# A five-layer graph network: place reads, keys, dense add and spreads of layer 0 in another order, edge attributes split by VectorE

## The chip, the cores and the metric

One core of a Trainium2 chip runs the whole program. The metric is device time in microseconds. The kernel before took 4790.86 us (median of 3 runs, 4787.79 to 4794.45). Engines are named as the profile names them: PE (TensorE, with PEld for its weight loads), DVE (VectorE), ACT (ScalarE), POOL (GpSimd) and SP (SyncE, which here only issues DMAs). A "q" behind an engine's name is its sequencer: register work, waits and DMA issues.

## The reference

A graph of 12500 nodes with 64 features and 200000 edges, sorted by destination, with 16 attributes each. Three graph convolutions, then a layer norm with a residual, then two GCN convolutions and a second layer norm:

```python
def conv(h, W, b):                       # three times, relu after the first two
    m = jnp.concatenate([h[dst], h[src], edge_attr], axis=1) @ W + b
    return jax.ops.segment_sum(m, dst, num_segments=n_nodes)
x = _layernorm(x + L0(x))
def _gcn_conv(x, W, b, src, dst, norm, n_nodes):   # twice, relu after the first
    h = x @ W
    msgs = h[src] * norm[:, None]
    return jax.ops.segment_sum(msgs, dst, num_segments=n_nodes) + b
x = _layernorm(x + L1(x))
```

Since the sums are linear, the kernel sums rows of h over each node's edges first and multiplies by the weights afterwards. The sums of the edge attributes (with a column of ones, which gives the degree) are the same for all layers and are made once, in layer 0.

## The kernel before, in words

Most source rows are summed through a matrix of edge counts. For the first 8960 nodes (20 batches of 448, `DENSE`) a matrix "source node by destination node" of small counts is built in layer 0, stored to DRAM, and used by all five layers: PE multiplies the node features (`parts`, each float32 as three bfloat16 parts: two of them, the high ones, in `chunk_high`, the low one in `chunk_low`) by the counts. The remaining edges are gathered row by row by POOL with indirect DMAs and summed through one-hot matrices.

Layer 0 is a list of 150 positions, written out in program order on every engine. In each of the first 140, one window of the matrix is built out of 16 bins. For a bin DVE writes two one-hot matrices into a slot of `ring`, which has six slots (lines 1324 and 1326, `hot_bin`); PE multiplies them into one half of a pair of banks (line 1590, `sum_bin`); ACT copies each finished pair to `counts` as 8-bit floats (line 849, `evict`), eight evictions a position; SP stores the window. From position 10 on PE also works through one chunk of 14 blocks of an earlier batch's matrix: its `chunk_high` products (line 1598) are interleaved with the bins 0 to 13, its `chunk_low` products (line 1629) come behind bin 15. A batch takes seven positions, at whose end DVE adds the dense sums to `sums_own` (lines 1345 and 1347, `add_dense`).

The edges are cut into 196 groups of 1024, called units here. Of these 138 only need their edge attributes summed (edge units, one a position, positions 0 to 137); 58 also have gathered rows (loose units, positions 4, 6, 8, 10, 13 and so on). For each unit, in this order: SP loads the attributes; ACT spreads them (line 710, which also leaves their upper 16 bits readable as bfloat16); POOL makes the two lower parts in two dependent subtractions (lines 667 and 669, `split_edges`); DVE writes a one-hot of the destinations (line 1138, `hot_group`); PE sums (line 1427, for loose units lines 1433 and 1438 too); DVE reads the place of the group in the table of nodes into a register (line 1073, `group_place`) and adds the sums there (line 1064, for loose units lines 1068 and 1070 too). The edge unit of position t+1 gets its one-hot in position t.

Every seventh position (`TURN_AT`: 4, 11, 18, ...) the keys of the next batch, gathered by POOL, are turned by a PE transpose into a pair of banks in the middle of the order of bins (`PAIRS`, `PAIR_OF`), copied out by DVE (line 1301) and decoded in seven further steps, each waiting for the one before (lines 1303 to 1314).

Within a position DVE's order is: dense add (if a batch has ended), bins 0 to 3, keys (if any), bins 4 to 7, adds of the last loose and of this edge unit, one-hot of this position's loose unit, bins 8 to 11, one-hot of the next edge unit, bins 12 to 15, stages. PE's order is: transpose of keys, edge sums, the 16 bins with the chunk's high products, the loose unit's products, the low products, stages. ("Stages" are the steps of finished batches: degree, convolution, turning of the result. They start every few positions.) ACT's: stages, evictions 0 and 1, spread of this position's loose unit, evictions 2 to 4, spread of the next edge unit, evictions 5 to 7.

The waits that matter here: a bin on DVE waits until PE has used the bin six before (`bin_done`); PE waits for both halves of the bin (`bin_hot`) and for the eviction of the pair two before (`evicted`); the dense add waits for the low products (`counts_used`), and the next batch's first high product for the dense add (`dense_added`). A wait for one semaphore is part of the waiting instruction; of several, all but one are instructions of their own (line 320 in the profile).

Of the kernel before, what the change touches and what calls it, by code (L numbers as in the profile page):

```python
# [20 lines left out]
def bass_gnn_resnorm(nc, x, src, dst, edge_attr, W, b, out):  # L21
# [124 lines left out]
    PAIRS = []  # L146
    TURN_AT = {CHUNKS * d - 3: d for d in range(1, DENSE)}
    PAIRS.append(("keys", 0))
    for t in range(BUILT):
        if t in TURN_AT:  # L150
            PAIRS.append(("keys", TURN_AT[t]))
        PAIRS.extend(("bins", t * PER_WINDOW // 2 + i) for i in range(PER_WINDOW // 2))
    PAIR_OF = {use: u for u, use in enumerate(PAIRS)}

    with ExitStack() as ctx:
# [461 lines left out]
        def _(pool):  # L617
# [42 lines left out]
            with pool.If(is_uneven < 1):  # L660
                pool.wait_ge(S["x_stored"], 16 * CHUNKS)

                def split_edges(u):

                    high, mid, low = (edge_f[:, u % 2, :, at:at + ED] for at in PART_AT)
                    pool.wait_ge(S["edge_spread"], u + 1)
                    pool.tensor_tensor(mid, high, edge_high[:, u % 2, :, 0:ED], ALU.subtract).then_inc(S["edge_rest"], 1)  # L667
                    pool.wait_ge(S["edge_rest"], u + 1)
                    pool.tensor_tensor(low, mid, edge_high[:, u % 2, :, PART_AT[1]:PART_AT[1] + ED], ALU.subtract
                                       ).then_inc(S["edge_split"], 1)  # L670

# [12 lines left out]
                for t in range(-1, first_plan.span):  # L684
                    for of, at in ((LOOSE_UNIT_AT, t), (EDGE_UNIT_AT, t + 1)):
                        if at in of:
                            split_edges(of[at])
# [15 lines left out]
        def _(act):  # L703
# [134 lines left out]
            with act.If(is_uneven < 1):  # L838
                spread = spread_edges(S["summed"])

                def evict(number):

                    w, i = divmod(number, PER_WINDOW // 2)
                    use = PAIR_OF["bins", number]
# [4 lines left out]
                    act.copy(to[:, :, :, i, :],  # L849
                             pair_bank[use % 2][:, :, 0:COLUMNS].rearrange("p i (b c) -> p i b c", c=SPAN),  # L850
# [11 lines left out]
                for t in range(first_plan.span):  # L862
# [28 lines left out]
        def _(dve):  # L891
# [194 lines left out]
            def add_unit(u):  # L1086
# [201 lines left out]
            with dve.If(is_uneven < 1):  # L1288
# [45 lines left out]
                def unit(u):  # L1334
                    hot_group(S["summed"], u, UNITS[u][1], u % 2)
# [388 lines left out]
```

## Time and profile before

| | us |
|---|---|
| median of 3 runs | 4790.86 |
| lowest, highest | 4787.79, 4794.45 |
| profiled execution | 4795.04 |
| span of its instructions | 4793.4 |
| PE busy in the span | 4273.5 (89%) |
| DVE busy | 2623.7 (55%) |
| ACT busy | 1300.0 (27%) |
| POOL busy | 2756.9 (58%) |

The rows below come from the profiled execution. Busy time is the union of an engine's instructions; "idle before" is the engine's idle time just ahead of the instructions of a group, with what ended it; "issue" means that the profile shows nothing the engine waited for. Starts are microseconds from the beginning of the span. An instruction's duration reaches to its last write, and the next on the same engine can start a little before that.

### The profile page before, as it was taken

The numbers are of one execution on the slowest core, as the hardware profiler recorded it, in microseconds if no ns is written. First come the engines' busy times: TensorE is split into PE (matmuls) and PEld (weight loads), VectorE is DVE, ScalarE is ACT, GpSimd is POOL, SyncE is SP. The second block draws the span as 40 slices with busy tenths as digits, with TensorE's granted clock in tenths as the row PEclk, the third lists the DMA queues.
The fourth block names the chain that finished last, engine by engine and source line by source line (L and its number), as shares of the span: only waits on it lengthen the run. The fifth ranks groups of instructions, "written<-read, shape, count | busy, mean of one in ns | idle before, by whom it ended". The sixth has DMA issues, their size and how long they took to land.

```text
span 4793.4 us, 78228 instructions
## 1 busy us (share of the span) xinstructions
PE 4273.5 (89%) x29751; PEld 2085.6 (44%) x29752; DVE 2623.7 (55%) x6899; ACT 1300.0 (27%) x2063; POOL 2756.9 (58%) x2740
## 2 busy tenths in 40 slices
PE   1478878778788889999999999999999999999998
PEld 0233333333333334555554445554455555555554
DVE  5688888888888882222221455555344433344444
ACT  1655555555555552000100111111011111000001
POOL 0354455445454540777774677764577774766764
PEclk7689999999999999999999999999999999999999
DMA  5344545445454557666678666667767768766664
GB/s 62 96 160 152 162 159 168 151 155 162 160 162 157 162 159 219 203 198 201 191 204 228 195 187 195 191 193 202 213 199 206 209 196 234 203 186 193 192 188 135
DMA packets 943556, 861.49 MB, mean 180 GB/s; under 512 B 235004, under 2 KB 887336, under 8 KB 943081
## 3 DMA queue, kind: packets, MB, share of 16 engines
q1 hardware_dynamic: 828552, 727.56, 50.1%
q0 software_dynamic: 74880, 115.33, 9.6%
q10 hardware_dynamic: 39746, 13.52, 1.5%
q8 instruction: 242, 3.96, 0.4%
q14 instruction: 136, 1.11, 0.1%
HBM read 715.92 MB, written 140.26 MB: 179 GB/s over the span
## 4 chain that ended last, share of the span: by engine, by line
PE 68%; DVE 22%; issue 3%; POOL 2%; DVEq 2%; DMA 1%; ACT 1%; SPq 1%; ACTq 0%; POOLq 0%
PE dense_sum L1598 16%; PE pair L1598 15%; PE dense_sum L1629 11%; PE pair L1629 8%; DVE work L1326 6%; DVE work L1324 6%; DVE onehot L1138 5%; PE pair L1590 3%; POOL row_parts L628 2%; PE window L1433 2%; PE conv L1515 2%; DVEq L1073 2%; PE window L1427 1%; PE side L1500 1%; PE conv L1518 1%
## 5 line engine op out<-in xcount | busy, mean ns | idle before, releaser
L1598 PE MATMUL dense_sum<-counts,parts 128*128 128x448 fp8e4 x5880 | 1462.4, 353 | 9.2 <-DMA counts<-matrix 5.9
L628 POOL DMA_INDIRECT row_parts<-table_a,index_all x928 | 960.4, 1035 | 531.3 <-issue 292.3
L628 POOL DMA_INDIRECT row_parts<-table_b,index_all x928 | 963.2, 1038 | 499.6 <-issue 368.9
L1590 PE MATMUL pair<-work 128*128 128x392 bf16 x2240 | 745.0, 340 | 328.2 <-DVE work L1326 275.9
L849 ACT CAST counts<-pair 128x784 fp8e4<-128x784 f32 x1120 | 881.7, 814 | 539.5 <-PE pair L1590 529.2
L1598 PE MATMUL pair<-counts,parts 128*128 128x448 fp8e4 x3920 | 789.9, 353 | 0.0
L1598 PEld LDWEIGHTS dense_sum<-counts,parts 128*128 128x128 bf16 x5880 | 553.3, 98 | 478.5 <-issue 93.7
L1326 DVE TENSOR_SCALAR work<-iota_x,work 128x392 bf16<-128x392 f16 x2240 | 706.5, 315 | 0.0
L1324 DVE TENSOR_SCALAR work<-count,work 128x128 bf16<-128x128 bf16 x2240 | 607.4, 271 | 106.4 <-PE pair L1590 103.6
L1629 PE MATMUL dense_sum<-counts,parts 128*64 128x448 fp8e4 x5880 | 639.7, 357 | 0.0
L676 POOL DMA_INDIRECT row_parts<-table_x,index_all x464 | 550.6, 1187 | 127.1 <-issue 122.6
L1590 PEld LDWEIGHTS pair<-work 128*128 128x128 bf16 x2240 | 214.2, 97 | 845.4 <-ACT counts L849 469.4
L1598 PEld LDWEIGHTS pair<-counts,parts 128*128 128x128 bf16 x3920 | 363.1, 98 | 405.5 <-issue 90.9
L667 POOL TENSOR_TENSOR edge_held<-edge_held 128x128 f32<-128x128 f32 x196 | 149.5, 763 | 656.5 <-ACT edge_held L710 655.9
L1138 DVE TENSOR_TENSOR onehot<-count,near 128x1024 bf16<-128x1024 bf16 x428 | 518.2, 1211 | 0.7
L1629 PE MATMUL pair<-counts,parts 128*64 128x448 fp8e4 x3920 | 424.2, 356 | 0.0
L1068 DVE TENSOR_TENSOR sums_own<-window,sums_own 64x128 f32 x174 | 48.7, 280 | 661.2 <-PE window L1438 440.6
L1629 PEld LDWEIGHTS dense_sum<-counts,parts 128*64 128x64 bf16 x5880 | 298.2, 110 | 257.3 <-issue 81.7
L1197 DVE RECIPROCAL work<-work 128x448 f32<-128x448 f32 x84 | 247.6, 2949 | 124.3 <-ACT work L728 124.0
L1068 DVE TENSOR_TENSOR sums_own<-pair,sums_own 64x128 f32 x116 | 32.8, 283 | 494.9 <-PE pair L1438 410.0
L1629 PEld LDWEIGHTS pair<-counts,parts 128*64 128x64 bf16 x3920 | 198.0, 109 | 179.0 <-issue 60.8
L1210 DVE RECIPROCAL work<-work 128x448 f32<-128x448 f32 x56 | 165.1, 2948 | 74.2 <-ACT work L762 73.7
(206 smaller groups left out, 2854.4 us busy)
## 6 DMA issues: line engine op xcount, KB each, us to landing
counts<-matrix SPq DMA_DIRECT2D x700, 784.0 KB
matrix<-counts SPq DMA_DIRECT2D x140, 784.0 KB, 3.9
row_parts<-table_a,index_all POOLq DMA_INDIRECT x928
row_parts<-table_b,index_all POOLq DMA_INDIRECT x928
edge_in<-in_edge_attr_dram SPq DMA_DIRECT2D x195, 64.0 KB
table_a<-turned_parts SPq DMA_DIRECT2D x56, 168.0 KB
table_b<-turned_parts SPq DMA_DIRECT2D x56, 168.0 KB
row_parts<-table_x,index_all POOLq DMA_INDIRECT x464
```

The lines of the kernel that those rows point to most:

```text
L628: pool.indirect_dma_start(out=row_parts[:, k, j, :], out_offset=None, in_=tables[layer], in_offset=bass.IndirectOffsetOnAxis(ap=of_tile(j) ...
L667: pool.tensor_tensor(mid, high, edge_high[:, u % 2, :, 0:ED], ALU.subtract).then_inc(S["edge_rest"], 1)
L676: pool.indirect_dma_start(out=row_parts[:, i % 2, j, :], out_offset=None, in_=tables[0], in_offset=bass.IndirectOffsetOnAxis(ap=index_all[ ...
L849: act.copy(to[:, :, :, i, :], pair_bank[use % 2][:, :, 0:COLUMNS].rearrange("p i (b c) -> p i b c", c=SPAN), saturate=False).then_inc(S["e ...
L1138: dve.tensor_tensor(onehot[:, k, :, :], each(count_16[:, :]), spread(of_group(near, g)), ALU.is_equal).then_inc(S["onehot_ready"], 1)
L1197: dve.reciprocal(dinv[:, k, :], d_stage[:, k, :]).then_inc(S["dinv_ready"], 1)
L1210: dve.reciprocal(d_stage[:, k, :], q_stage[:, k, :]).then_inc(S["rstd_ready"], 1)
L1324: dve.tensor_scalar(ring[:, slot, 0:P], count_16[:, :], lane_f[d % 2][:, b:b + 1], None, ALU.is_equal).then_inc(S["bin_hot"], 1)
L1326: dve.tensor_scalar(ring[:, slot, P:P + COLUMNS], iota_x[:, :], x_f[d % 2][:, b:b + 1], None, ALU.is_equal).then_inc(S["bin_hot"], 1)
L1590: pe.matmul(pair_bank[use % 2][:, number % 2, 0:COLUMNS], ring[:, slot, 0:P], ring[:, slot, P:P + COLUMNS], start=True, stop=True).then_in ...
L1598: pe.matmul(dense_of(layer, batch), parts[:, c * CHUNK + i, 0:2 * D], counts_of(slot, i), start=first, stop=False)
L1629: ins = pe.matmul(dense_of(layer, batch)[column, :, :], parts[:, c * CHUNK + i, 2 * D:3 * D], counts_of(slot, i), start=False, stop=q == p ...
```

## The change

Five things are moved in layer 0, and one goes to another engine; the computed values are the same.

- The two subtractions of each unit's attributes are done by DVE right behind the unit's one-hot (`split_edges` of DVE, which the other branch of the kernel already had), no longer by POOL, which only issues gathers.
- The place of a unit is read behind the one-hot and split of the next edge unit, ahead of bins 12 to 15, and kept for the add.
- The dense add stands behind bins 0 to 3.
- The keys are turned into free columns of another bank, so that the bins' pairs simply alternate; the copy out of that bank stands behind the adds (`take_keys`), the decoding behind bin 15.
- Both spreads of a position stand behind evictions 0 and 1.
- On PE the wait for a chunk's counts and its high products start with bin 2, not bin 0; two waits for the keys' copy are added, and the one for the last edge unit's add stands first.

```diff
@@ POOL @@
-                def split_edges(u):
-                    high, mid, low = (edge_f[:, u % 2, :, at:at + ED] for at in PART_AT)
-                    pool.wait_ge(S["edge_spread"], u + 1)
-                    pool.tensor_tensor(mid, high, edge_high[:, u % 2, :, 0:ED], ALU.subtract).then_inc(S["edge_rest"], 1)
-                    pool.wait_ge(S["edge_rest"], u + 1)
-                    pool.tensor_tensor(low, mid, edge_high[:, u % 2, :, PART_AT[1]:PART_AT[1] + ED], ALU.subtract
-                                       ).then_inc(S["edge_split"], 1)
...
                 for t in range(-1, first_plan.span):
-                    for of, at in ((LOOSE_UNIT_AT, t), (EDGE_UNIT_AT, t + 1)):
-                        if at in of:
-                            split_edges(of[at])
@@ ACT @@
                         for i in range(2):
                             evict(t * PER_WINDOW // 2 + i)
-                    if t in LOOSE_UNIT_AT:
-                        spread(LOOSE_UNIT_AT[t], LOOSE_UNIT_AT[t] % 2)
+                    for of, at in ((LOOSE_UNIT_AT, t), (EDGE_UNIT_AT, t + 1)):
+                        if at in of:
+                            spread(of[at], of[at] % 2)
                     if t < BUILT:
-                        for i in range(2, 5):
-                            evict(t * PER_WINDOW // 2 + i)
-                    if t + 1 in EDGE_UNIT_AT:
-                        spread(EDGE_UNIT_AT[t + 1], EDGE_UNIT_AT[t + 1] % 2)
-                    if t < BUILT:
-                        for i in range(5, 8):
+                        for i in range(2, 8):
                             evict(t * PER_WINDOW // 2 + i)
@@ DVE @@
-            def add_unit(u):
+            def add_unit(u, at):
 
                 held = ADDS_AFTER[u - 1] if u else 0
                 dve.wait_ge(S["summed"], u + 1)
                 reach(dve, S["added"], held)
-                at = group_place(UNITS[u][1])
...
-                def decode(d):
-
-                    turned_keys = pair_bank[PAIR_OF["keys", d] % 2][:, 0, 0:BINS]
+                def take_keys(d):
+
+                    turned_keys = low_bank[0][:, 3 * WINDOW:3 * WINDOW + BINS]
                     dve.wait_ge(S["key_turned"], d + 1)
                     dve.tensor_copy(key_i, turned_keys).then_inc(S["decoded"], 1)
+
+                def decode(d):
+
                     dve.wait_ge(S["decoded"], d + 1)
...
                 def unit(u):
                     hot_group(S["summed"], u, UNITS[u][1], u % 2)
+                    split_edges(u, u % 2)
...
                 for t in range(first_plan.span):
+                    four_bins(t, 0)
                     adds_at(0, t, added)
-                    four_bins(t, 0)
-                    if t in TURN_AT:
-                        decode(TURN_AT[t])
                     four_bins(t, 1)
                     for of, at in ((LOOSE_UNIT_AT, t - 1), (EDGE_UNIT_AT, t)):
                         if at in of:
-                            add_unit(of[at])
+                            add_unit(of[at], places.pop(of[at]))
                             added = ADDS_AFTER[of[at]]
+                    if t in TURN_AT:
+                        take_keys(TURN_AT[t])
                     if t in LOOSE_UNIT_AT:
                         unit(LOOSE_UNIT_AT[t])
                     four_bins(t, 2)
                     if t + 1 in EDGE_UNIT_AT:
                         unit(EDGE_UNIT_AT[t + 1])
+                    for of, at in ((LOOSE_UNIT_AT, t), (EDGE_UNIT_AT, t + 1)):
+                        if at in of:
+                            places[of[at]] = group_place(UNITS[of[at]][1])
                     four_bins(t, 3)
+                    if t in TURN_AT:
+                        decode(TURN_AT[t])
                     steps_at(stages(EVEN, 0), first_plan, t)
@@ PE @@
                     if number % 2 == 0:
-                        pair_free(use)
+                        reach(pe, S["evicted"], pair - 1)
...
                     has_chunk = first_plan.chunk_at[t] is not None
+                    reach(pe, S["decoded"], 1 + sum(1 for at in TURN_AT if at < t))
+                    if t - 1 in EDGE_UNIT_AT:
+                        reach(pe, S["added"], ADDS_AFTER[EDGE_UNIT_AT[t - 1]])
...
-                    if has_chunk:
-                        chunk_ready(0, t)
                     for i in range(PER_WINDOW):
                         if t < BUILT:
                             sum_bin(t, i)
-                        if has_chunk and i < CHUNK:
-                            chunk_high(0, t, i)
+                        if has_chunk and i == PER_WINDOW - CHUNK:
+                            chunk_ready(0, t)
+                        if has_chunk and i >= PER_WINDOW - CHUNK:
+                            chunk_high(0, t, i - (PER_WINDOW - CHUNK))
...
+                        pe.wait_ge(S["decoded"], 1 + sum(1 for at in TURN_AT if at <= t))
                         pe.wait_ge(S["onehot_ready"], loose + 1)
```

DVE's `split_edges`, as it stands in both kernels:

```python
def split_edges(u, k):
    high, mid, low = (edge_f[:, k, :, at:at + ED] for at in PART_AT)
    reach(dve, S["edge_spread"], u + 1)
    dve.tensor_tensor(mid, high, edge_high[:, k, :, 0:ED], ALU.subtract).then_inc(S["edge_rest"], 1)
    reach(dve, S["edge_rest"], u + 1)
    dve.tensor_tensor(low, mid, edge_high[:, k, :, PART_AT[1]:PART_AT[1] + ED], ALU.subtract).then_inc(S["edge_split"], 1)
```

## Rows read from the trace of the kernel before

**Rows 1.** The page: DVE's busy share in 40 equal slices, in tenths.

```profile
DVE  5688888888888882222221455555344433344444
```

**Rows 2.** Two stretches: busy us (instructions) of PE, PEld, DVE, ACT, POOL; clock, DMA.

```profile
170.00:1820.00 1650.00, 1309.57 (x8611) 579.60 (x8612) 1369.32 (x5257) 951.63 (x1433) 825.38 (x869) 0.97 0.48 156
1900.00:4790.00 2890.00, 2867.97 (x20543) 1455.62 (x20544) 1166.40 (x1474) 286.63 (x562) 1923.62 (x1856) 1.00 0.69 198
```

**Rows 3.** Groups by line, 160 to 1830 us: busy us, mean ns, idle before.

```profile
L1590 PE MATMUL pair<-work 128*128 128x392 bf16 x2240 | 745.0, 340 | 328.2 <-DVE work L1326 275.9 <-ACT counts L849 48.5
L1326 DVE TENSOR_SCALAR work<-iota_x,work 128x392 bf16<-128x392 f16 x2240 | 706.5, 315 | 0.0
L1324 DVE TENSOR_SCALAR work<-count,work 128x128 bf16<-128x128 bf16 x2240 | 607.4, 271 | 106.4 <-PE pair L1590 103.6
...
L1138 DVE TENSOR_TENSOR onehot<-count,near 128x1024 bf16<-128x1024 bf16 x196 | 237.3, 1211 | 0.0
...
L1064 DVE TENSOR_TENSOR edge_resid<-window,edge_resid 49x128 f32 x196 | 55.4, 283 | 96.7 <-issue 50.8 <-DVE sums_own L1070 45.1
...
L1345 DVE TENSOR_TENSOR sums_own<-dense_sum,sums_own 64x448 f32<-64x448 f32 x18 | 11.1, 616 | 30.0 <-PE dense_sum L1629 30.0
...
L1301 DVE CAST work<-pair 128x112 int32<-128x112 f32 x20 | 5.5, 274 | 53.9 <-PE pair L1579 39.1 <-issue 14.8
```

**Rows 4.** Waits, 160 to 1830 us: total us, times, longest us.

```profile
DVE work L1324 <- PE pair L1590: 103.6, 75, 3.1
...
DVE work L1301 <- PE pair L1579: 39.1, 18, 2.8
...
PE window L1427 <- issue: 10.8, 6, 2.8
```

**Rows 5.** The chain that ended last, around 1021 us: start, us, what.

```profile
1020.82 0.28 DVE sums_own L1068
...
1021.12 0.30 DVE sums_own L1070
...
1021.52 0.31 DVEq L1073
...
1022.24 0.28 DVE edge_resid L1064
```

**Rows 6.** DVE in order of time, 1007 to 1034 us: start, us, engine, line.

```profile
1007.12 0.26 DVE L1324 TENSOR_SCALAR work<-count,work 128x128 bf16<-128x128 bf16 x1 [1.28 <-PE pair L1590]
...
1007.52 0.25 DVE L1324 TENSOR_SCALAR work<-count,work 128x128 bf16<-128x128 bf16 x1
...
1008.27 0.28 DVE L1064 TENSOR_TENSOR edge_resid<-window,edge_resid 49x128 f32 x1 [0.26 <-issue]
1008.47 1.21 DVE L1138 TENSOR_TENSOR onehot<-count,near 128x1024 bf16<-128x1024 bf16 x1
...
1033.57 0.28 DVE L1064 TENSOR_TENSOR edge_resid<-window,edge_resid 49x128 f32 x1
```

**Rows 7.** The place read, 1007 to 1009 us: duration ns, first and last start.

```profile
L1073 DVEq TENSOR_LOAD <-h_stage x1: 299/299/299, 1007.6 to 1007.6; - x1
```

**Rows 8.** The place read, 1031 to 1034 us.

```profile
L1073 DVEq TENSOR_LOAD <-h_stage x1: 302/302/302, 1031.7 to 1031.7; - x1
```

**Rows 9.** DVE and POOL in order of time, 1024 to 1026.5 us.

```profile
1024.02 1.21 DVE L1138 TENSOR_TENSOR onehot<-count,near 128x1024 bf16<-128x1024 bf16 x1
...
1024.87 0.63 POOL L667 TENSOR_TENSOR edge_held<-edge_held 128x128 f32<-128x128 f32 x1 [9.61 <-ACT edge_held L710]
1025.16 0.39 DVE L1324 TENSOR_SCALAR work<-count,work 128x128 bf16<-128x128 bf16 x1
...
1026.24 0.24 DVE L1324 TENSOR_SCALAR work<-count,work 128x128 bf16<-128x128 bf16 x1
```

**Rows 10.** The chain that ended last, at 1026 us.

```profile
1026.25 0.19 PE dense_sum L1598
```

**Rows 11.** ACT in order of time, at 1009 us.

```profile
1008.89 0.31 ACT L710 COPY edge_held<-edge_in 128x128 f32<-128x128 f32 x1
```

More of the change, by code:

```diff
@@ L144, in trail @@
         return max(PLANS[layer].start.values()) + STORE_STEP[layer] + 3 - PLANS[layer].span
-    PAIRS = []
     TURN_AT = {CHUNKS * d - 3: d for d in range(1, DENSE)}
-    PAIRS.append(("keys", 0))
-    for t in range(BUILT):
-        if t in TURN_AT:
-            PAIRS.append(("keys", TURN_AT[t]))
-        PAIRS.extend(("bins", t * PER_WINDOW // 2 + i) for i in range(PER_WINDOW // 2))
-    PAIR_OF = {use: u for u, use in enumerate(PAIRS)}
     with ExitStack() as ctx:
@@ L843, in evict @@
                     w, i = divmod(number, PER_WINDOW // 2)
-                    use = PAIR_OF["bins", number]
                     to = counts[:, 2 + w % 2, :].rearrange("p (b g i c) -> p i b g c", b=BLOCKS, i=2, c=SPAN)
@@ L849, in evict @@
                     act.copy(to[:, :, :, i, :],
-                             pair_bank[use % 2][:, :, 0:COLUMNS].rearrange("p i (b c) -> p i b c", c=SPAN),
+                             pair_bank[number % 2][:, :, 0:COLUMNS].rearrange("p i (b c) -> p i b c", c=SPAN),
                              saturate=False).then_inc(S["evicted"], 1)
@@ L1355, in _ @@
                 added = 0
+                places = {}
+                take_keys(0)
                 decode(0)
                 unit(0)
+                places[0] = group_place(UNITS[0][1])
                 for t in range(first_plan.span):
+                    four_bins(t, 0)
                     adds_at(0, t, added)
-                    four_bins(t, 0)
-                    if t in TURN_AT:
-                        decode(TURN_AT[t])
                     four_bins(t, 1)
@@ L1564, in _ @@
             with pe.If(is_uneven < 1):
-                def pair_free(use):
-                    if use > 1:
-                        what, number = PAIRS[use - 2]
-                        if what == "bins":
-                            pe.wait_ge(S["evicted"], number + 1)
-                        else:
-                            pe.wait_ge(S["decoded"], number + 1)
                 def turn_keys(d):
-                    use = PAIR_OF["keys", d]
                     pe.wait_ge(S["key_landed"], 16 * (d + 1))
-                    pair_free(use)
-                    pe.transpose(pair_bank[use % 2][:, 0, 0:BINS], key_tile[:, :], ident[0:BINS, 0:BINS]
+                    pe.transpose(low_bank[0][:, 3 * WINDOW:3 * WINDOW + BINS], key_tile[:, :], ident[0:BINS, 0:BINS]
                                  ).then_inc(S["key_turned"], 1)
@@ L1584, in sum_bin @@
                     number = t * PER_WINDOW + i
-                    use = PAIR_OF["bins", number // 2]
+                    pair = number // 2
                     slot = number % RING
                     if number % 2 == 0:
-                        pair_free(use)
+                        reach(pe, S["evicted"], pair - 1)
                     pe.wait_ge(S["bin_hot"], 2 * number + 2)
-                    pe.matmul(pair_bank[use % 2][:, number % 2, 0:COLUMNS], ring[:, slot, 0:P],
+                    pe.matmul(pair_bank[pair % 2][:, number % 2, 0:COLUMNS], ring[:, slot, 0:P],
                               ring[:, slot, P:P + COLUMNS], start=True, stop=True).then_inc(S["bin_done"], 1)
@@ L1642, in first_position @@
                         pe.wait_ge(S["edge_split"], u + 1)
-                        if t - 1 in EDGE_UNIT_AT:
-                            reach(pe, S["added"], ADDS_AFTER[EDGE_UNIT_AT[t - 1]])
                         edge_sums(window[0], u % 2, onehot[:, u % 2, :, :], 2 * WINDOW).then_inc(S["summed"], 1)
-                    if has_chunk:
-                        chunk_ready(0, t)
                     for i in range(PER_WINDOW):
```

## The prediction

> **What bounds the kernel now.** The page first. VectorE (DVE) is the busiest engine in the first third of the span and falls back afterwards [rows 1]; that third is layer 0, the only layer the diff touches; in the other four PE is busy 2868 of 2890 us [rows 2], and nothing there changes. Its 140 building positions lie between 170 and 1820 us, 1650 us or 11.8 us each, with DVE busy for 1369 us, TensorE (PE) 1310, ScalarE (ACT) 952, GpSimd (POOL) 825 [rows 2]. None is full, so the waits matter. The groups of instructions [rows 3] divide DVE's 281 us of idle time: ahead of L1324 (first half of a bin) 106.4, ahead of L1064 (the add of a unit's edge sums) 96.7, ahead of L1301 (taking the turned keys) 53.9, ahead of L1345 (dense add) 30.0.
>
> How the waits hang together: the ring has six slots, so DVE runs six bins ahead of PE. At a position's end PE has the low products, perhaps a loose unit, the stages and the next edge sums; DVE fills six bins meanwhile and then waits for bin 0 of the new position (75 waits, 103.6 us, 1.4 us each [rows 4]). From there DVE makes the remaining ten bins, the adds and the one-hots, the ring drains during each one-hot, and PE ends bin 15 right behind DVE. So this loop closes once per position: DVE from bin 6 to bin 15, then PE's end work. A microsecond added to DVE between bin 6 and bin 15 lengthens the position, whether or not DVE waits elsewhere; one moved to between bin 15 and bin 6 goes into the 1.4 us wait. That is how I price each move. There are 138 edge units and 58 loose ones, 196 in all; 58 positions have both, 80 only the edge unit.
>
> **The splits come to DVE.** Two subtractions per unit, 128 float32 columns each, the second waiting for the first. Rows before show no such DVE instruction. Nearest is L1064, a two-input add over 128 columns: 0.283 us [rows 3], the next instruction starting 0.20 after it (1008.27 to 1008.47 [rows 6]). A dependent pair of that kind is spaced 0.30 (1020.82 to 1021.12 [rows 5]). Per unit 0.30 + 0.20 = 0.50, rounded up to 0.51 for the strided operands: 196 x 0.51 = +100 us. From below 0.40 (both spaced 0.20): +78. From above 0.63 (both at 0.283 + 0.03, nothing overlapped): +123. It lies after the one-hot, inside bins 6 to 15, so nothing covers it. I take +100.
>
> **GpSimd's subtractions go.** The first bin after a one-hot takes 0.39 us when GpSimd's subtraction runs beside it, 0.24 otherwise (1025.16 against 1026.24, with L667 from 1024.87 [rows 9]). Over the group: mean 271 ns against some 245 undisturbed, 26 ns x 2240 = 58 us [rows 3]. Bounds 0 (the gathers delay as much instead) and -69 (all above 240 ns); I take -55. The Trainium skill (SBUF — State Buffer, Who interferes with whom) says the same of the fast modes, but adds that a VectorE instruction with two SBUF inputs contends with a GpSimd instruction that reads SBUF; by that the new subtractions could be held up by gathers, and the sum be some 29 us higher (the third rival). PE also waited for a late split in six places, 10.8 us [rows 4]; those end: -8.
>
> **The place reads.** Before, each is read just ahead of its add: the 96.7 us ahead of L1064. After, the read follows the edge unit's second subtraction. A read blocks DVE's sequencer: from its start to the start of the instruction behind it 0.72 us (1021.52 to 1022.24 [rows 5]), 0.1 of it address arithmetic that stays with the add. When can the sequencer run ahead? At 1031.7 it reads while DVE still has bins queued, and the add at 1033.57 has nothing to wait for [rows 6, 8]. But where a bin waits for PE, the read starts only once that bin has started (read 1007.6 [rows 7], bin 1007.52, add 1008.27 [rows 6]). So an unmet wait stops the sequencer, and everything behind it. The second subtraction always has an unmet wait, on the first. The read then starts beside it and outlasts its 0.20 by some 0.50; a second read adds 0.62. 80 x 0.50 + 58 x 1.12 = 105 us. The adds lose their 96.7, except about 0.2 us of address work behind each loose add (58 x 0.2 = 12). Net 105 + 12 - 97 = +20. Bounds: -85 (all hidden) and +50 (reads at their longest more often; not likely with DVE idle beside them).
>
> **Dense add behind the first four bins.** DVE idles 30.0 us ahead of L1345 in 18 places, 1.7 each [rows 3]; four bins, 0.40 each (1007.12 to 1007.52 [rows 6]), fill 1.6 of it. PE can run bins 0 to 2 before it needs the cleared bank, since the wait for the chunk now stands behind them. -1.5 x 18 = -27; bounds 0 and -30.
>
> **Keys.** The wait for the turned keys, 39.1 us in 18 places, 2.2 each [rows 4], goes. The take (0.27) stands behind the adds, when the keys are long there. But the ring's wait at bin 6, absent in these positions, comes back: 1.4, rather 1.6 here since most turn positions follow a loose unit, and 0.3 for the transpose (a bin's product, L1590, is 0.34 [rows 3]): 1.9. The decode, seven dependent steps of about L1301's length or 1.9 us, comes behind bin 15 and takes up what the next position would have waited, some 0.6 here. -2.2 + 1.9 - 0.6 = -0.9, less a little for own_term, which the convolution of a turn position then awaits: 19 x -0.8 = -15. Bounds 0 and -40.
>
> **PE's order.** The high products shift by two bins, so the last stands alone behind bin 15 ahead of the low products: +0.19 (1026.25 [rows 10]) in the 130 positions with a chunk, where DVE waits for PE at the end: 75 + 18 + 18 of them, 85%: +21. Bounds 0 and +25. The counts loads gain slack that nothing used. New waits on decoded and added at a position's start are met half a position earlier: nothing.
>
> **Spreads, SP, POOL.** An edge spread moves ahead of three evictions. That delays eviction 2 by 0.3 us, while PE is six bins behind and DVE next looks at it eight bins later: nothing. The edge split is thereby never late. The loose spread keeps its place; at 1008.89 + 0.31 it ended 0.48 ahead of its one-hot's end (1008.47 + 1.21) [rows 6, 11], which now comes up to 0.5 earlier: nothing, just. POOL's gathers lose a wait for ACT and may start earlier; they still wait for the buffer. SP's loads wait for the spread of two units before, which is not later.
>
> **Sum.** 100 - 55 - 8 + 20 - 27 - 15 + 21 = +36 us, say +35, on the profiled execution's 4795.0: 4830. That execution is 4.2 above the median of the runs, 4790.9, so 4826 in their terms.
>
> **Rivals.** *Reads hidden.* The sequencer might go on to the read while the second subtraction waits in the engine's queue; then 105 us vanish: 4826 - 105 = 4721. For it: the read at 1031.7 ran some eight instructions ahead. Against: the read at 1007.6 held behind a waiting bin. The Trainium skill (Advanced Engine Details and Errata, Sequencer Loop) describes engine instructions as pushed into a queue where they wait, other work being read meanwhile; the 1007.6 row does not agree. Chance 0.10.
> *PE takes the bound.* If bin 6's wait is PE's own limit, DVE's extra middle work (100 - 55 + 20 = 65) comes out of the 103.6 us of waits: 4761, faster. It decides if PE, not DVE's last bin, sets when the low products start. For it: PE is busy 1310 of 1650. Against: PE idles 275.9 us for DVE's bins, L1590 behind L1326 [rows 3]. Chance 0.17.
> *Splits dearer.* 0.63 each (+23), spreads late at the loose units (0.4 x 58 = +23), and gathers holding up a subtraction of each unit by the 0.15 that a bin lost (x 196 = +29): up to 4901, typically 4880. Chance 0.13.
> *Nothing seen.* The gains of dense add, keys and contention at their upper bounds (another 42 us) cancel the cost: 4784. Chance 0.13.
>
> **Numbers.** The forecast, 4826 with its own range 4800 to 4860, has 0.47. Faster by over 0.2% (below 4781, about what a measurement of this kernel can tell from no change): 0.10 + 0.17 + 0.01 = 0.28. Within: 0.13 + 0.02 = 0.15. Slower: 0.57. For 8 in 10 the range takes in the PE rival and most of the dear one, leaving out the hidden reads: 4750 to 4882.
>
> **What would show it.** Right: two DVE subtractions per unit of some 0.28 us; idle time of 0.4 and 1.0 us ahead of bin 12, ended by nothing but the sequencer; none ahead of L1064 and the take; L1324's mean near 245 ns; about 1.3 us ahead of bin 6 still. Wrong: no idle time ahead of bin 12; bin 6's waits shrunk by what was added; subtractions over 0.35 us; or the position's length shorter than 11.8 us.

## The result and the profile after

The changed kernel is slower: 4914.56 us median of four runs (4908.62 to 4919.96) against 4792.65 (4787.79 to 4795.09) of the kernel before, a ratio of 1.0255 with a 95% interval of 1.0238 to 1.0273. The forecast was 4826, with 4882 as its upper end. It had the sign, and it was 89 us short of the time: +35 was said, +122 was measured. The profiled execution took 4908.62 us, with a mean granted TensorE clock of 0.958 of full speed; before, the mean was 0.978.

First where the time went. The position grew from 11.97 to 12.95 us in the mean over 125 building positions (14 to 138, from one start of PE's bin 0 to the next, in both traces). 0.98 x 125 = 122: the whole loss lies there. By kind, positions with a loose unit went from 12.75 to 14.86 us, those that end a batch, with the dense add behind them, fell from 11.44 to 10.84, those with turned keys from 13.54 to 13.11, and plain ones without a loose unit rose from 10.40 to 11.16.

The page of the changed kernel, DVE's busy share in 40 equal slices, in tenths:

```profile
DVE  5687877777878777122222245545444444354544
```

It answers to [rows 1]. DVE is no fuller in layer 0 than before, rather emptier (7 where 8 stood), and layer 0 reaches into one slice more. So DVE had more to do and was yet idle for longer.

The groups by line, 160 to 1950 us (busy us, mean ns, idle before):

```profile
L1304 DVE TENSOR_SCALAR work<-iota_x,work 128x392 bf16<-128x392 f16 x2240 | 716.0, 320 | 0.1
L1302 DVE TENSOR_SCALAR work<-count,work 128x128 bf16<-128x128 bf16 x2240 | 560.7, 250 | 306.3 <-PE pair L1566 215.3 <-issue 88.1
L1113 DVE TENSOR_TENSOR onehot<-count,near 128x1024 bf16<-128x1024 bf16 x196 | 237.0, 1209 | 0.0
L1122 DVE TENSOR_TENSOR edge_held<-edge_held 128x128 f32<-128x128 f32 x196 | 57.2, 292 | 6.8
L1040 DVE TENSOR_TENSOR edge_resid<-window,edge_resid 49x128 f32 x196 | 54.6, 279 | 13.4 <-DVE sums_own L1046 10.9 <-issue 1.4
L1120 DVE TENSOR_TENSOR edge_held<-edge_held 128x128 f32<-128x128 f32 x196 | 54.2, 277 | 0.0
...
L1324 DVE TENSOR_TENSOR sums_own<-dense_sum,sums_own 64x448 f32<-64x448 f32 x18 | 11.1, 616 | 15.0 <-PE dense_sum L1605 14.9
```

Against [rows 3]: the two new subtractions, L1120 and L1122, take 277 and 292 ns. The idle time ahead of the add (now L1040) fell from 96.7 to 13.4 us, that ahead of the dense add (L1324) from 30.0 to 15.0. The first half of a bin, now L1302, is shorter, 250 ns instead of 271, and yet the idle time ahead of it went from 106.4 to 306.3 us. The waits of the same stretch say when (total us, times, longest us):

```profile
DVE work L1302 <- PE pair L1566: 215.3, 107, 4.6
DVE work L1302 <- issue: 88.1, 138, 1.3
```

The second row is the one the forecast spoke of: idle time that nothing but the sequencer ends, ahead of bin 12, from the place reads. 79.4 us of it lie in the 125 positions, 0.64 each: 0.37 where only the edge unit's place is read and 1.01 where there are two reads, against the 0.4 and 1.0 of the forecast. The first row is the wait of bin 6 for PE. It was 103.6 us in 75 waits [rows 4], and should have stayed at about 1.3 us each; it is 2.0 us each in 107 waits. PE has become late at the end of a position. One position shows why. DVE in order of time, 999 to 1039 us of the changed kernel:

```profile
999.74 1.22 DVE L1113 TENSOR_TENSOR onehot<-count,near 128x1024 bf16<-128x1024 bf16 x1
1000.88 0.28 DVE L1120 TENSOR_TENSOR edge_held<-edge_held 128x128 f32<-128x128 f32 x1
1001.20 0.29 DVE L1122 TENSOR_TENSOR edge_held<-edge_held 128x128 f32<-128x128 f32 x1
...
1002.47 0.25 DVE L1302 TENSOR_SCALAR work<-count,work 128x128 bf16<-128x128 bf16 x1 [0.98 <-issue]
...
1009.76 0.34 DVE L1302 TENSOR_SCALAR work<-count,work 128x128 bf16<-128x128 bf16 x1 [2.94 <-PE pair L1566]
...
1038.65 0.25 DVE L1302 TENSOR_SCALAR work<-count,work 128x128 bf16<-128x128 bf16 x1 [4.21 <-PE pair L1566]
```

The place reads of 1000 to 1003 us (duration ns; first and last start):

```profile
L1049 DVEq TENSOR_LOAD <-h_stage x2: 302/303/304, 1001.2 to 1001.8; - x2
```

The reads start beside the second subtraction, at 1001.2, not in the long one-hot ahead of it, and hold bin 12 up until 1002.47. Since the one-hot began, DVE has made no bin for PE. PE in order of time over the same place (start, us; idle before in brackets):

```profile
999.74 0.35 PE L1574 MATMUL dense_sum<-counts,parts 128*128 128x448 fp8e4 x1
...
1000.10 0.35 PE L1574 MATMUL dense_sum<-counts,parts 128*128 128x448 fp8e4 x1
1003.10 0.48 PE L1566 MATMUL pair<-work 128*128 128x392 bf16 x1 [2.65 <-DVE work L1304]
1003.38 0.58 PE L1574 MATMUL dense_sum<-counts,parts 128*128 128x448 fp8e4 x1
...
1005.15 0.53 PE L1566 MATMUL pair<-work 128*128 128x392 bf16 x1
1005.48 0.58 PE L1574 MATMUL dense_sum<-counts,parts 128*128 128x448 fp8e4 x1
1005.85 0.68 PE L1420 MATMUL window<-onehot,row_parts 128*128 128x128 bf16 x8
1006.46 1.52 PE L1605 MATMUL dense_sum<-counts,parts 128*64 128x448 fp8e4 x14
```

And the stretches of that place (length; busy us of PE, PEld, DVE, ACT, POOL; granted clock, DMA):

```profile
1003.00:1006.00 3.00, 2.90 (x10) 1.30 (x11) 3.00 (x16) 1.09 (x2) 0.00 (x0) 0.50 0.00 0
1006.00:1009.00 3.00, 3.00 (x43) 2.17 (x41) 0.82 (x5) 0.83 (x2) 0.00 (x0) 1.00 0.60 234
```

PE idles 2.65 us, and when bin 12 comes the granted clock is 0.50: the lower of TensorE's two levels, 1.2 instead of 2.4 GHz. A high product takes 0.58 us instead of the 0.35 it took at 1000.10, a bin's product 0.53 where [rows 3] had 0.34. In the next 3 us, in which PE works without a break, the clock is back at 1.00. One bin with its high product takes 0.36 us at full clock (999.74 to 1000.10) and 0.70 here (1003.38 to 1005.48 is three of them). From bin 12 to the products behind the last high one 2.75 us pass here (1003.10 to 1005.85); in a kernel below whose clock stays up (the place read between the two subtractions) it is 1.50 (1026.26 to 1027.76 there). So some 1.3 us later comes everything that DVE then waits for: bin 6 waits 2.94 us here. Counted over layer 0 from 290 us on (ahead of that PE is just starting up), the clock stands at the lower level in 67 stretches (low stretches, below) of together 229 us; in the trace before there are 4, of 17 us. The Trainium skill (TensorE: Matmul & The Clock Gate, HAM oscillation — how this bites in real kernels) describes the same pattern in another kernel: bursts of products with idle time between them, each burst beginning throttled. The rows agree with it, 0.50 behind the idle time and 1.00 after some work. The forecast had no term for the clock. Since work at the lower level takes up to twice as long (0.70 against 0.36), up to half of the 229 us, 114, can be loss: an estimate from these rows, which the next runs put to the test.

### The profile page after: what moved, and what is told of

It is laid out like the page before. It is cut to its first block, busy times and chain, and to the rows that moved or that the text cites. A ratio compares the mean times of both kernels' runs of the same rounds, so it can differ in the third digit from the quotient of the medians.

```text
span 4907.0 us, 78354 instructions
## 1 busy us (share of the span) xinstructions
PE 4319.4 (88%) x29751; PEld 2120.8 (43%) x29752; DVE 2678.0 (55%) x7291; ACT 1301.1 (27%) x2063; POOL 2463.0 (50%) x2348
## 4 chain that ended last, share of the span: by engine, by line
PE 73%; DVE 20%; issue 2%; DVEq 2%; DMA 1%; ACT 1%; SPq 1%; ACTq 0%; POOL 0%; POOLq 0%
PE dense_sum L1574 18%; PE pair L1574 15%; PE dense_sum L1605 13%; PE pair L1605 8%; DVE work L1304 5%; DVE onehot L1113 5%; DVE work L1302 4%; PE pair L1566 4%; PE window L1420 2%; PE window L1414 2%; PE conv L1502 2%; DVEq L1049 1%; PE side L1487 1%; DVE edge_held L1122 1%; PE conv L1505 1%
## 5 line engine op out<-in xcount | busy, mean ns | idle before, releaser
L1574 PE MATMUL dense_sum<-counts,parts 128*128 128x448 fp8e4 x5880 | 1504.7, 361 | 12.2 <-DVE sums_own L1326 7.8
L1566 PE MATMUL pair<-work 128*128 128x392 bf16 x2240 | 734.3, 353 | 404.8 <-DVE work L1304 366.3
L660 POOL DMA_INDIRECT row_parts<-table_x,index_all x464 | 515.8, 1112 | 835.1 <-PE window L1414 705.6
L1302 DVE TENSOR_SCALAR work<-count,work 128x128 bf16<-128x128 bf16 x2240 | 560.7, 250 | 306.3 <-PE pair L1566 215.3
L1605 PE MATMUL dense_sum<-counts,parts 128*64 128x448 fp8e4 x5880 | 667.1, 369 | 0.0
L1605 PEld LDWEIGHTS dense_sum<-counts,parts 128*64 128x64 bf16 x5880 | 307.7, 113 | 298.8 <-issue 134.8
L629 POOL DMA_INDIRECT work<-key_dram,cut_index x20 | 19.0, 948 | 494.2 <-PE window L1555 342.1
```

The source lines that it names most:

```text
L660: pool.indirect_dma_start(out=row_parts[:, i % 2, j, :], out_offset=None, in_=tables[0], in_offset=bass.IndirectOffsetOnAxis(ap=index_all[ ...
L1302: dve.tensor_scalar(ring[:, slot, 0:P], count_16[:, :], lane_f[d % 2][:, b:b + 1], None, ALU.is_equal).then_inc(S["bin_hot"], 1)
L1566: pe.matmul(pair_bank[pair % 2][:, number % 2, 0:COLUMNS], ring[:, slot, 0:P], ring[:, slot, P:P + COLUMNS], start=True, stop=True).then_i ...
L1574: pe.matmul(dense_of(layer, batch), parts[:, c * CHUNK + i, 0:2 * D], counts_of(slot, i), start=first, stop=False)
L1605: ins = pe.matmul(dense_of(layer, batch)[column, :, :], parts[:, c * CHUNK + i, 2 * D:3 * D], counts_of(slot, i), start=False, stop=q == p ...
```

## The experiments

Two theories stood: that the idle time ahead of bin 12 costs through TensorE's clock, and its rival, that it costs what it is long, the rest being splits, contention (DVE's bins held up by GpSimd's subtractions) and order that were priced wrong. Products added to fill PE's idle time write a place of a bank that nothing reads; all outputs are still computed.

**Filling PE's idle time, first try.** The changed kernel, with 20 products more ahead of bin 12 at each loose unit:

```
+ if i == 12 and t in LOOSE_UNIT_AT and t < BUILT:
+     for _ in range(20):
+         pe.matmul(low_bank[2][0:D, BATCH:512], count_16[:, 0:D], count_16[:, 0:D], start=True, stop=True)
```

> The changed kernel, with 20 small products (64 columns each, into columns that nothing reads) put into PE's order between bin 11 and bin 12 of every position with a loose unit; all other engines as they are. Clock theory: what went beyond the forecast is PE at half clock after its long idle time ahead of bin 12; kept busy there, its granted clock stays at 1.0, the 67 low stretches of layer 0 go to under 15, and 80 us come back: 4835. Rival, DVE's path alone: the position is longer because DVE has more to do between bin 6 and bin 15, and the clock is a by-product: 4915, or some 10 us more for the added products.

Measured: 4900.9 us, 1.0225 [1.0208, 1.0243] of the kernel before, mean clock 0.960. PE in order of time in this kernel:

```profile
1000.90 0.82 PE L1626 MATMUL conv<-count 128*64 128x64 bf16 x20
...
1003.62 0.33 PE L1566 MATMUL pair<-work 128*128 128x392 bf16 x1 [1.90 <-DVE work L1304]
...
1017.55 2.82 PE L1605 MATMUL dense_sum<-counts,parts 128*64 128x448 fp8e4 x14
```

Here the idle time left behind the products is 1.90 us, and elsewhere the low products still take 2.82 us, where the changed kernel's row above has 1.52. 59 low stretches are left of 67. The filling was too short, so this run decides nothing between the theories.

**Filling it properly.** The same with 80 products at each loose unit and 45 in every other position.

```
- if i == 12 and t in LOOSE_UNIT_AT and t < BUILT:
-     for _ in range(20):
+ if i == 12 and t < BUILT:
+     for _ in range(80 if t in LOOSE_UNIT_AT else 45):
```

> The changed kernel with more of the added products that nothing reads (80 between bin 11 and bin 12 in positions with a loose unit, 45 in the others), since the 20 of the run before took only 0.55 us of 2.7 and left 59 low stretches. Clock theory: with the idle time mostly filled the granted clock stays at 1.0, under 20 low stretches are left, and 80 us come back: 4835. DVE's path alone: 4915 or more.

Measured: 4832.59 us (4829.31 to 4836.74), 1.0090 [1.0073, 1.0107], mean clock 0.994. 300 to 1700 us of the changed kernel, then of this one:

```profile
300.00:1700.00 1400.00, 1078.35 (x6957) 492.04 (x6955) 1117.15 (x4405) 743.65 (x1124) 423.27 (x384) 0.93 0.46 148
```

```profile
300.00:1700.00 1400.00, 1274.65 (x14157) 709.07 (x14155) 1174.90 (x4630) 780.12 (x1182) 449.14 (x407) 1.00 0.50 157
```

Seven thousand products more, and in the same time DVE gets through 225 instructions more. Its groups by line, 160 to 1850 us:

```profile
L1302 DVE TENSOR_SCALAR work<-count,work 128x128 bf16<-128x128 bf16 x2217 | 556.6, 251 | 228.6 <-PE pair L1566 136.6 <-issue 88.0
...
L1326 DVE TENSOR_TENSOR sums_own<-dense_sum,sums_own 64x448 f32<-64x448 f32 x18 | 11.3, 626 | 0.6
```

The idle time from the reads is the same as in the changed kernel, 88.0 against 88.1; the waits of bin 6 fell from 215.3 to 136.6 (to 139.1 with the 23 bins that lie behind this view). So 4914.6 - 4832.6 = 82 us of the loss are the clock, as far as the control that follows shows. What is left, 4832.6, is within 7 us of the forecast's 4826, in part by luck, as the ladder below shows.

**Control: the same products on the kernel before**, 30 in every position ahead of bin 12.

```
+ if i == 12 and t < BUILT:
+     for _ in range(30):
```

> Control: the kernel before, with 30 such products in every position. Its trace has only 17 us at half clock after its first positions, so by the clock theory nothing is to be had: 4785 to 4800. If the added products help by something else than the clock, it gets faster by as much as the changed kernel did: 4710.

Measured: 4794.23 us, 0.9997 [0.9987, 1.0007]. The products by themselves bring nothing where the clock does not fall.

**The place reads back at the add**, in the changed kernel.

```
-def add_unit(u, at):
+def add_unit(u):
...
     reach(dve, S["added"], held)
+    at = group_place(UNITS[u][1])
```

> The changed kernel with the place reads back ahead of their adds; splits, keys, dense add, spreads and PE's order stay as changed. DVE's path alone: the reads cost 105 + 12 us behind the split and 97 at the add, so 20 us come back: 4895. Clock theory: PE's idle time ahead of bin 12 gets 0.5 to 1.1 us shorter, most low stretches go, and some 80 us come back on top: 4815.

Measured: 4795.02 us, 1.0006 [0.9996, 1.0015], mean clock 0.979, 2 low stretches of 7 us. The move of the reads alone cost 4914.6 - 4795.0 = 120 us, where the forecast said 20, and without it the rest of the change is worth nothing either way.

**The place read between the two subtractions**, so that its sequencer work lies ahead of the unmet wait instead of behind it.

```
     dve.tensor_tensor(mid, high, edge_high[:, k, :, 0:ED], ALU.subtract).then_inc(S["edge_rest"], 1)
+    between()      # places.update({u: group_place(UNITS[u][1])})
     reach(dve, S["edge_rest"], u + 1)
```

> The changed kernel with each unit's place read issued between its two subtractions, ahead of the wait of the second. If an unmet wait holds the sequencer, and nothing else does, the read now starts while the one-hot still runs and is hidden by it: 105 us by DVE's path alone, 4810; by the clock theory PE's idle time ahead of bin 12 falls to about 1.5 us, the clock stays up and another 80 us come back: 4730. If the read waits for DVE to be empty, nothing changes: 4915.

Measured: 4728.49 us (4724.54 to 4729.77), 0.9865 [0.9848, 0.9881], mean clock 0.986. DVE in order of time in this kernel:

```profile
1023.97 1.22 DVE L1113 TENSOR_TENSOR onehot<-count,near 128x1024 bf16<-128x1024 bf16 x1
1025.11 0.29 DVE L1120 TENSOR_TENSOR edge_held<-edge_held 128x128 f32<-128x128 f32 x1
1025.43 0.29 DVE L1123 TENSOR_TENSOR edge_held<-edge_held 128x128 f32<-128x128 f32 x1
1025.64 0.25 DVE L1303 TENSOR_SCALAR work<-count,work 128x128 bf16<-128x128 bf16 x1
```

The place reads of 1021 to 1028 us in this kernel (duration ns; first and last start):

```profile
L1049 DVEq TENSOR_LOAD <-h_stage x2: 301/306/311, 1021.6 to 1022.6; - x2
```

The second of them, which belongs to the unit of these rows, starts at 1022.6, ahead even of the one-hot. No idle time stands ahead of bin 12, and the whole group L1303 names PE alone as what ended its idle time, and the sequencer no longer:

```profile
L1303 DVE TENSOR_SCALAR work<-count,work 128x128 bf16<-128x128 bf16 x2240 | 568.6, 254 | 134.8 <-PE pair L1563 130.5
```

So here a read hides, but for some 5 us ahead of the second subtraction (its idle time is 11.4 us against 6.8), when no unmet wait stands ahead of it, and is exposed when one does. Against the kernel with the clock held up, 4832.6 - 4728.5 = 104 us is the price of exposure, 88 of them the idle time itself; the forecast had 105. The Trainium skill (Advanced Engine Details and Errata, Sequencer Loop) has engine instructions pushed into a queue, where they wait for their semaphores; by that the read would be hidden behind the second subtraction as well. These runs bear it out only for instructions whose wait is met.

**The splits back on GpSimd**, all else as changed.

```
 def unit(u):
     hot_group(S["summed"], u, UNITS[u][1], u % 2)
-    split_edges(u, u % 2)
...
+pool.wait_ge(S["edge_spread"], u + 1)
+pool.tensor_tensor(mid, high, edge_high[:, u % 2, :, 0:ED], ALU.subtract).then_inc(S["edge_rest"], 1)
+pool.wait_ge(S["edge_rest"], u + 1)
+pool.tensor_tensor(low, mid, edge_high[:, u % 2, :, PART_AT[1]:PART_AT[1] + ED], ALU.subtract).then_inc(S["edge_split"], 1)
```

> The changed kernel with the two subtractions of each unit back on GpSimd; reads, keys, dense add, spreads and PE's order stay as changed. DVE's path alone: 100 us of subtractions go and 55 us of delay by GpSimd come back: 4870. Clock theory: PE's idle time ahead of bin 12 of a loose position shrinks from about 2.5 to 2.0 us, which may or may not hold the clock: 4790 if it does, 4870 if not. The read has no unmet wait ahead of it then, so it starts during the one-hot and is hidden: by that another 100 us, 4690 to 4770.

Measured: 4696.36 us, 0.9798 [0.9781, 0.9815], mean clock 0.982. With the splits gone there is no unmet wait ahead of the reads, so they hide here too. Against the kernel with the read between the subtractions, the splits on DVE cost 4728.5 - 4696.4 = 32 us. The 140 building positions of the two, GpSimd's splits first:

```profile
171.00:1724.00 1553.00, 1301.25 (x8626) 574.68 (x8627) 1368.03 (x5271) 956.71 (x1437) 904.58 (x869) 0.97 0.52 167
```

```profile
171.00:1761.00 1590.00, 1259.55 (x8622) 575.22 (x8621) 1416.40 (x5655) 955.42 (x1438) 529.61 (x476) 0.98 0.51 163
```

**The dense add back ahead of the first four bins**, on the kernel with GpSimd's splits.

```
-    four_bins(t, 0)
     adds_at(0, t, added)
+    four_bins(t, 0)
```

> The splits back on GpSimd, and the dense add back ahead of bins 0 to 3. By the forecast its move is worth 1.5 us in each of 18 positions: 27 us slower than 4696, 4723. If PE's end work decides there anyway: 4696.

Measured: 4717.88 us (4711.37 to 4726.07), 0.9849 [0.9833, 0.9866], so the move is worth 21.5 us; the forecast had 27. The 18 dense adds of the building positions, first in this kernel (160 to 1740 us) and then with the move (160 to 1715):

```profile
L1335 DVE TENSOR_TENSOR sums_own<-dense_sum,sums_own 64x448 f32<-64x448 f32 x18 | 11.1, 617 | 33.9 <-PE dense_sum L1616 33.9
```

```profile
L1335 DVE TENSOR_TENSOR sums_own<-dense_sum,sums_own 64x448 f32<-64x448 f32 x18 | 11.1, 617 | 6.0 <-PE dense_sum L1616 5.9
```

28 us of idle time become 21.5 us of time.

**The kernel before with the reads alone moved behind the one-hot.**

```
-def add_unit(u):
+def add_unit(u, at):
...
     if t + 1 in EDGE_UNIT_AT:
         unit(EDGE_UNIT_AT[t + 1])
+    for of, at in ((LOOSE_UNIT_AT, t), (EDGE_UNIT_AT, t + 1)):
+        if at in of:
+            places[of[at]] = group_place(UNITS[of[at]][1])
```

> The kernel before with one part of the change alone: the place reads behind the one-hot of the next edge unit. GpSimd still splits, so nothing with an unmet wait stands ahead of the read. If that wait was what exposed it in the changed kernel, the read is hidden by the one-hot, and the 97 us ahead of the adds go but for 12: 4705. If the read costs as much there as in the changed kernel: 4810 or more.

Measured: 4719.34 us, 0.9847 [0.9831, 0.9863]. The very edit that cost 120 us in the changed kernel is worth 72 us here. The group of the add in this kernel, 160 to 1760 us, has 13.8 us of idle time left of 96.7 [rows 3], while bin 6's waits for PE grew from 103.6 [rows 4] to 142.4, which took back a part (the execution shown took 4734.9 us, the longest of the four):

```profile
L1064 DVE TENSOR_TENSOR edge_resid<-window,edge_resid 49x128 f32 x196 | 54.5, 278 | 13.8 <-DVE sums_own L1070 12.7
```

```profile
DVE work L1323 <- PE pair L1594: 142.4, 70, 8.1
```

**PE's order.** The high products go with bins 0 to 13 again, in the kernel with GpSimd's splits; a second kernel leaves the change's order and puts the last four high products right behind bin 11, into PE's idle time.

```
-if has_chunk and i >= PER_WINDOW - CHUNK:
-    chunk_high(0, t, i - (PER_WINDOW - CHUNK))
+if has_chunk and i < CHUNK:
+    chunk_high(0, t, i)
```

> The splits back on GpSimd, as in the kernel that took 4696, and PE's high products again with bins 0 to 13, so that none stands alone behind bin 15. By the forecast's term the lone product costs 0.19 us in most positions: 21 us come back, 4675. If it costs nothing (PE catches up before bin 15, or DVE is the bound anyway): 4696.

> The splits back on GpSimd, and the high products 10 to 13 right behind bin 11, where PE waits for the one-hot; bins 12 to 15 stand alone. By the forecast's term the lone product behind bin 15 is saved (4675), and PE's bins 12 to 15 each have 0.19 us less behind them, which matters only where PE trails there. If neither matters: 4696.

Measured: 4665.70 us (4660.76 to 4669.62), 0.9741 [0.9725, 0.9757], and 4667.09 us, 0.9752 [0.9736, 0.9768]. Either is worth some 30 us against the 4696.4, where the forecast put 21 on the order; the first, 2.6% faster than the kernel before, is the fastest version found, with the second too close to tell apart. In part this may be the clock again: from 290 us on the kernel with GpSimd's splits has 31 us of low stretches, the first of these two none. How much it is was not separated.

The same order with the splits on DVE and the read between them:

> The changed kernel with the reads between the two subtractions (4728) and PE's high products with bins 0 to 13: the lone product cost 31 us where GpSimd splits, so 4698 here. Against 4666 with GpSimd's splits at the same order this prices the splits on DVE with the clock out of the way: 32 us, where the forecast had 45.

Measured: 4724.26 us, 0.9858 [0.9842, 0.9875], only 4 us better than with the change's order, where 4698 was expected. Against 4665.7 the splits on DVE so cost 59 us with this order, and not 32. Its mean clock is lower, 0.977, and the reason looked like the clock once more, so it ran again with 40 added products in every position:

> The kernel that took 4724 (reads between the subtractions, high products with bins 0 to 13), with 40 added products that nothing reads between bin 11 and bin 12 of every position. There the move of the high products brought 4 us, where it brought 31 with GpSimd's splits; the trace has 106 us at half clock against 44 with the high products moved. Clock theory: kept busy, PE holds its clock and 20 us come back: 4704, the forecast's 21 us below 4728. If the lone product costs nothing with DVE's splits: 4724.

Measured: 4730.82 us, 0.9864 [0.9848, 0.9881], with the clock up at 0.989. That expectation missed: a higher clock did not bring the 20 us. Most of the time at the lower level that it counts lies in the start of the layer; from 290 us on it was 31 us, and with the added products 3. One difference between the two kernels with the read between the subtractions is seen ahead of the second subtraction, this order first, then the change's order:

```profile
L1123 DVE TENSOR_TENSOR edge_held<-edge_held 128x128 f32<-128x128 f32 x196 | 57.3, 292 | 19.6 <-DVE edge_held L1120 12.9 <-issue 1.0
```

```profile
L1123 DVE TENSOR_TENSOR edge_held<-edge_held 128x128 f32<-128x128 f32 x196 | 57.3, 292 | 11.4 <-DVE edge_held L1120 5.4
```

8 us go there. Why the order is worth 30 us with GpSimd's splits and 4 with DVE's stays open.

## Why the prediction was wrong, point by point

The runs give a ladder from the kernel before to the changed one, each step the difference of two medians. A step's size holds for its place in the ladder: with the other order of PE's products the splits cost 59 us, and the order itself is worth 31 or 4:

| step | forecast | measured | from |
|---|---|---|---|
| place reads moved, with no unmet wait ahead | | -72 | before, reads alone moved |
| the same reads behind the second subtraction | together +20 | +104 | 4832.6 - 4728.5 |
| splits on DVE, contention, late splits | 100 - 55 - 8 = +37 | +32 | 4728.5 - 4696.4 |
| dense add | -27 | -21.5 | 4717.9 - 4696.4 |
| keys and PE's order | -15 + 21 = +6 | -1 | the rest: 4696.4 - 4719.3 + 21.5 |
| TensorE's clock | 0 | +82 | 4914.6 - 4832.6 |
| sum | +36 | +123 | |

**The step that failed** is the rule by which every move was priced: "A microsecond added to DVE between bin 6 and bin 15 lengthens the position", and by what it is long. It counts DVE's time and takes PE's end work as a constant; TensorE's clock stands in it at nothing, without a reason. The added idle time ahead of bin 12 falls together with the one-hot into a single break of PE (2.65 us above), and behind such breaks PE's bins 12 to 15, the high products between them, and in other places the low products and the loose sums run at 1.2 GHz. The end work was not constant; it was the larger loss, 82 of 122 us, and no rival named it. The trace before gave little warning. The clock of 0.97 in [rows 2] comes from the layer's start; two stretches of the kernel before show it:

```profile
160.00:290.00 130.00, 86.02 (x407) 35.00 (x407) 105.69 (x419) 75.54 (x108) 80.84 (x74) 0.68 0.31 105
...
300.00:1700.00 1400.00, 1119.89 (x7514) 498.78 (x7511) 1158.05 (x4415) 803.80 (x1215) 706.86 (x753) 1.00 0.50 161
```

What it did show was that PE already idled behind a one-hot, with the sequencer's and the splits' time still to be added to that:

```profile
1025.93 0.33 PE L1590 MATMUL pair<-work 128*128 128x392 bf16 x1 [1.21 <-DVE work L1326]
```

**What was luck.** Without the clock the ladder comes to +41 us, near the forecast's +36, but not because every term was right: the reads were forecast 12 us too low, the splits 5 too high, keys and order 7 too high, and the dense add's gain 5.5 too large. The rule also fails without the clock: bin 6's waits for PE gave way where DVE got more to do (156.8 to 134.8 us, with the splits) and grew where it lost idle time (103.6 to 142.4, with the reads moved in the kernel before).

**The place reads.** That an unmet wait stops the sequencer, so that a read behind the second subtraction is exposed, held: 104 us against 105. The gain at the add was read off the idle time, 97 less 12. That idle time went as forecast, but the gain is 72 by the run on the kernel before and 66 between the two kernels with splits on DVE (4795.0 - 4728.5). So the term was +32 to +38 without the clock, not +20, and +120 with it. The rival "reads hidden" fell.

**The splits.** The subtractions have the duration forecast, 0.28 and 0.29 us, and the spacing, 0.53 per unit (1025.11 to 1025.64) against 0.51. The gain from contention came out near its 55: between the kernels with splits on GpSimd and on DVE (reads hidden in both) DVE's busy time over the building positions rises by 48 us (1368.0 to 1416.4), though the subtractions take 196 x 0.53 = 104 of its time, 11 of them idle. So all else got some 45 us cheaper, and the forecast's 100 - 55 fits the busy time. The mean of a bin's first half fell from 271 ns before to 250 in the changed kernel, 47 us over 2240 bins. Of the added time only 32 us reached the end, as bin 6's waits shrank:

```profile
L1314 DVE TENSOR_SCALAR work<-count,work 128x128 bf16<-128x128 bf16 x2240 | 589.9, 263 | 156.8 <-PE pair L1577 153.0
```

That is 156.8 us with GpSimd's splits and 134.8 with DVE's (L1303 above). The clock works the other way: 31 us at the lower level with GpSimd's splits, 3 with DVE's, so up to 14 us at half speed may hide in the 32; this was not separated. The rival "PE takes the bound", which has added middle work come out of the waits, is true of part of this term, and not of the reads in the changed kernel, behind which these waits grew. The hold-up by gathers that the third rival priced did not show: 58 of the 196 pairs of subtractions ran beside a GpSimd instruction in the changed kernel, with means of 274 and 292 ns, the others with 278 and 292.

**Dense add, keys, order.** The dense add came out at four fifths of its forecast; 15.0 of its 30.0 us of idle time stayed in the changed kernel, and 6.9 with the clock held up (waits of L1324 in that kernel), so half of what stayed was the clock as well. The wait for the turned keys went, as forecast. Keys and order were measured only together, as the remainder; if the order costs the 31 us that it does with GpSimd's splits, the keys and what else is in it bring about 32, near their upper bound of 40, but this was not run.

**The signs.** The idle time of bin 12, the subtractions and the bin's mean (250 ns, near the 245) were seen; "about 1.3 us ahead of bin 6 still" was not, and those 2.0 us were the trace of the wrong step. Of the rivals "splits dearer", 4880 to 4901, came nearest to the time, by dearer subtractions, late spreads and held-up subtractions, none of which the rows show.

## What to carry to other kernels

When an edit makes the feeding engine pause, add the pause to the break of TensorE that is already there, and price the work behind the break at both levels of the clock: here 88 us of pauses cost 82 us more that way. Place a register read where nothing with an unmet wait stands ahead of it: here it was hidden there, and behind a dependent instruction it held the next one up by 0.37 us, two reads by 1.01; the same move of the same reads was worth -72 and +120 us. Added products that nobody reads tell a clock effect from mere lateness, if a control shows what they do by themselves.

## What the runs showed of the hardware

Not expected was that the granted clock would fall to its lower level in the middle of a steady loop, behind a break of PE that came once per position, in 67 places. The place reads themselves took what they took before, 302 to 304 ns each; and the subtractions on DVE, beside GpSimd's gathers, took about as long as the add over as many columns (277 and 292 against 279 ns).
